# Two-layer graph kernel: x1 of 23 graphs turned by DRAM and VectorE, second layer run one graph later

## The edit

x1 of graphs 6 to 28 is stored to a DRAM scratch by ScalarE's queue, loaded back as 32x32 tiles by SyncE's queue (four transfers of 64 KB), and transposed by VectorE into the same PSUM bank that TensorE's transposes wrote. From iteration 8 on the second layer of a graph runs one iteration later (go and ag of k-3 in place of k-2), U runs two graphs ahead, and both halves of go stand together ahead of U. `x1t`, `g` and `y2` get two buffers and `at` five. The statistics of the second layer of graphs 6 to 30 come from sums accumulated by VectorE and squares accumulated by ScalarE, in place of VectorE's bn_stats. The small store of the scores is issued by ScalarE. The last iterations are put in a new order, with low halves of `at` by GpSimd, and the last but one result normalised by ScalarE.

```diff
+    DEEP = STEADY + 5
+    BY_DMA = DEEP + 2
+    TILED, TILED_END = DEEP - 2, GRAPHS - 3
+    SQUARES, SQUARES_END = TILED, GRAPHS - 1
...
-        at = sb("at", [P, 4, NB, N])
+        at = sb("at", [P, 5, NB, N])
...
 # sync
+            def load_x1_tiles(c):
+                if tiled(c):
+                    sp.wait_ge(s_x1[c % 2], x1_landed(c))
+                    if tiled(c - 2):
+                        sp.wait_ge(v_x1tiles, done_x1_tiles(c - 2))
+                    for t in range(TRANSFERS):
+                        sp.dma_start(x1s[t * TILE:(t + 1) * TILE, c % 2], x1_tiles[c % 2, t]).then_inc(s_x1s[c % 2], 16)
...
+            def deep_iteration(k):
+                spread_si(k + 1)
+                load_x1_tiles(k - 2)
+                load_x(k + 1)
+                load_adj_tiles(k + 4)
+                store(later(k, DEEP + 1, 3))
                 load_x_tiles(k + 6)
...
 # gpsimd
+            def deep_iteration(k):
+                low_e(k)
+                deviation_first(k - 1)
+                normalise_second(later(k, DEEP + 1, 3))
+                low_v(k)
+                add_bias(k)
+                low_xt(k + 3)
+                low_at(k - 1)
...
 # scalar
+            def store_x1(c):
+                if tiled(c):
+                    act.wait_ge(a_x1, done(c))
...
+                    act.dma_start(x1_out[c % 2], x1[:, c % 4]).then_inc(s_x1[c % 2], 16)
+            def second_squares(c):
+                if by_squares(c):
+                    act.wait_ge(v_y2, done(c))
...
+                    for b in range(NB):
+                        nc.scalar.activation(squares[:, b], y2[:, c % 2, b], ACT.Square, bias=sum2[:, c % 2, b:b + 1], scale=-float(D),
+                                             accum_out=squares2[:, c % 2, b:b + 1]).then_inc(a_squares, 1)
...
+            def deep_iteration(k):
+                high_x1(k - 3)
+                exponentials(k)
+                copy_xw(k)
+                high_at(k - 2)
+                high_e(k)
+                second_squares(k - 4)
+                high_g(k - 3, 0)
+                high_g(k - 3, 1)
+                score_sums(k + 2)
+                high_u(k + 2)
+                store_si(k + 2)
+                normalise_first(k - 1)
+                store_x1(k - 1)
+                high_v(k)
+                high_xt(k + 3)
...
 # vector
+                    if by_squares(c):
+                        for b in range(NB):
+                            last = nc.vector.scalar_tensor_tensor(y2[:, c % 2, b], ag_bank(c)[:, b, 0:D], 0.0, x1[:, c % 4, b],
+                                                                  ALU.max, ALU.add, accum_out=sum2[:, c % 2, b:b + 1])
...
+            def transpose_x1(c):
+                if tiled(c):
+                    dve.wait_ge(s_x1s[c % 2], x1_landed(c, TRANSFERS))
+                    nc.vector.transpose(ta_ps[:].rearrange("p d n -> p (d n)"),
+                                        x1s[:, c % 2].rearrange("p d q b -> p (d q b)")).then_inc(v_x1tiles, 1)
...
+            def deep_iteration(k):
+                transpose_x1(k - 3)
+                if k > DEEP + 1:
+                    degree_inverse(k - 4)
+                    aggregate(k - 4)
+                low_x1(k - 3)
+                if k > DEEP + 1:
+                    second_sum(k - 4)
+                edge_weights(k)
+                hops(k - 1)
+                first_sum(k - 1)
+                first_statistics(k - 1)
+                low_g(k - 3, 0)
+                transpose_adj(k + 2)
+                low_g(k - 3, 1)
+                transpose_x(k + 4)
+                low_u(k + 2)
+                row_inverse(k)
+                inner_hop(k)
...
 # tensor
-                ag_product(k - 2)
-                transpose_x1(k - 1)
...
+            def first_deep_iteration(k):
+                vh_product(k)
+                ev_product(k - 1)
+                u_product(k + 1)
+                eu_product(k)
+                u_product(k + 2)
+                broadcast_si(k + 1)
+
+            def deep_iteration(k):
+                vh_product(k)
+                ev_product(k - 1)
+                go_product(k - 3, 0)
+                go_product(k - 3, 1)
+                u_product(k + 2)
+                eu_product(k)
+                ag_product(k - 3)
...
             vh_product(LAST)
             ev_product(LAST - 1)
             eu_product(LAST)
+            transpose_x1(LAST - 2)
+            go_product(LAST - 3, 0)
+            go_product(LAST - 3, 1)
+            ev_product(LAST)
+            ag_product(LAST - 3)
+            transpose_x1(LAST - 1)
             go_product(LAST - 2, 0)
             go_product(LAST - 2, 1)
-            ev_product(LAST)
-            transpose_x1(LAST - 1)
-            ag_product(LAST - 2)
             go_product(LAST - 1, 0)
             go_product(LAST - 1, 1)
+            ag_product(LAST - 2)
             transpose_x1(LAST)
             ag_product(LAST - 1)
```

More of the change, by code:

```diff
@@ L50, in si_landed, with by_squares, done_squares, done_mv2 @@
         return 16 * ((c - BY_DMA) // 2 + 1)
+    def by_squares(c):
+        return SQUARES <= c < SQUARES_END
+    def done_squares(c):
+        return NB * (c - SQUARES + 1)
+    def done_mv2(c):
+        return (c + 1) if c < SQUARES else (SQUARES + c - SQUARES_END + 1)
+    def x1_landed(c, transfers=1):
+        return 16 * transfers * ((c - TILED) // 2 + 1)
+    def done_x1_tiles(c):
+        return (c - TILED + 1)
+    def done_x1t(c):
+        return (c + 1) if c < TILED else (TILED + c - TILED_END + 1)
     def done_tiled(c):
@@ L127, in go_bank @@
         def go_bank(c):
-            return {LAST - 1: u_ps, LAST: vh_ps}.get(c, go_ps)
+            return {LAST - 2: u_ps, LAST: vh_ps}.get(c, go_ps)
         def ag_bank(c):
-            return {LAST - 1: u_ps}.get(c, go_ps)
+            return {LAST - 2: u_ps, LAST: u_ps}.get(c, go_ps)
         s_x = [sem(f"s_x{i}") for i in range(2)]
@@ L135, in build @@
         s_adj = [sem(f"s_adj{i}") for i in range(2)]
+        s_x1 = [sem(f"s_x1{i}") for i in range(2)]
+        s_x1s = [sem(f"s_x1s{i}") for i in range(2)]
         s_res = [sem(f"s_res{i}") for i in range(2)]
@@ L240, in _ @@
             load_adj_tiles(6)
-            for k in range(STEADY, LAST):
+            for k in range(STEADY, DEEP):
                 iteration(k)
-            store(LAST - 3)
-            store(LAST - 2)
-            store(LAST - 1)
+            for k in range(DEEP, LAST):
+                deep_iteration(k)
+            for c in range(LAST - 4, LAST):
+                store(c)
             for b in range(NB):
@@ L265, in _ @@
                 nc.gpsimd.memset(u_lo[:, slot, :, D:D + ONES].bitcast(f32), 0.0).then_inc(g_ones, 1)
[L266 to L268 removed]
+            for slot in range(2):
+                nc.gpsimd.memset(g_hi[:, slot, :, D:D + ONES].bitcast(f32), 1.0).then_inc(g_ones, 1)
+                nc.gpsimd.memset(g_lo[:, slot, :, D:D + ONES].bitcast(f32), 0.0).then_inc(g_ones, 1)
+            gp.wait_ge(g_half, 4)
             def low(dst, src, hi, finished):
@@ L329, in normalise_second @@
                 if here(c):
-                    gp.wait_ge(v_mv2, done(c))
                     if here(c - 2):
                         gp.wait_ge(s_res[c % 2], landed(c - 2))
-                    deviation(1, mv2)
+                    if here(c - 1):
+                        gp.wait_ge(g_res, done(c - 1))
+                    if by_squares(c):
+                        gp.wait_ge(a_squares, done_squares(c))
+                        last = deviation_of_squares(c)
+                    else:
+                        gp.wait_ge(v_mv2, done_mv2(c))
+                        last = deviation(1, mv2)
+                    if c == LAST - 1:
+                        last.then_inc(g_shift, 1)
+                        return
                     gp.drain()
                     for b in range(NB):
-                        last = nc.gpsimd.tensor_scalar(res[:, c % 2, b], y2[:, b], ln_rstd[:, 1, b:b + 1],
+                        last = nc.gpsimd.tensor_scalar(res[:, c % 2, b], y2[:, c % 2, b], ln_rstd[:, 1, b:b + 1],
                                                        ln_shift[:, 1, b:b + 1], ALU.mult, ALU.add)
@@ L371, in _ @@
             low_at(2)
-            for k in range(STEADY, TAIL):
+            for k in range(STEADY, DEEP):
                 iteration(k)
[L374 to L383, removed]
+            for k in range(DEEP, LAST):
+                deep_iteration(k)
             add_bias(LAST)
             deviation_first(LAST - 1)
+            normalise_second(LAST - 4)
             low_at(LAST - 1)
+            deviation_first(LAST)
             normalise_second(LAST - 3)
-            deviation_first(LAST)
+            low_at(LAST)
             normalise_second(LAST - 2)
@@ L574, in _ @@
             high_x1(1)
-            for k in range(STEADY, TAIL):
+            for k in range(STEADY, DEEP):
                 iteration(k)
+            first_deep_iteration(DEEP)
```

(114 more changed lines are left out.)

229 lines of the change are left out of this document (115 added, 114 removed).

## The program it belongs to

```python
# layer 0 (x: 256x256, A = adj: 256x256)
Xw = x @ Wv + bv;  sj = Xw @ aw[:256];  si = Xw @ aw[256:]
alpha = A * exp(leaky_relu(sj[None, :] + si[:, None] + ab, 0.2))
T = alpha / (alpha.sum(-1) + 1e-12)
H = x@Wk[0]+bk[0] + (T@x)@Wk[1]+bk[1] + (T@T@x)@Wk[2]+bk[2]
x1 = layernorm(x + relu(H))
# layer 1
agg = (A @ x1) / max(A.sum(-1), 1e-6)
out = layernorm(x1 + relu(concat([x1, agg]) @ W.T))
```

## The kernel as it stood

| what | before |
|---|---|
| time, median of 3 | 409.9 us |
| the profiled execution's own time | 410.48 us |
| its span | 408.7 us |
| TensorE (PE) busy | 395.1 us, 97% |
| VectorE (DVE) busy | 334.8 us, 82% |
| GpSimd (POOL) busy | 307.0 us, 75% |
| ScalarE (ACT) busy | 270.1 us, 66% |
| HBM read, written | 29.50 MB, 8.41 MB |
| DMA packets, under 512 B | 157120, 136211 |
| chain that ended last, share on PE | 83% |
| granted TensorE clock, mean | 0.997 |

### One profiled run, no edit

The page is one execution under the profiler, slowest core; times in us unless marked ns, Lnnn a source line. Parts: engine busy times, 40 slices in busy tenths (PEclk is TensorE's granted clock), DMA queues, the critical chain, the costliest instruction groups (busy, mean ns, idle before and its releaser), DMA issues.

```text
span 408.7 us, 8113 instructions
## 1 busy us (share of the span) xinstructions
PE 395.1 (97%) x2491; PEld 352.5 (86%) x2491; DVE 334.8 (82%) x895; ACT 270.1 (66%) x555; POOL 307.0 (75%) x490
## 2 busy tenths in 40 slices
PE   7999999999999999999999999999999999999983
PEld 4888999888899999889989988999998889888772
DVE  3588888689888888888888889888888888887886
ACT  3657678476777667677766677776667677766541
POOL 1146687788888888888888888888888888876463
PEclk9999999999999999999999999999999999999998
DMA  7755455155545545545345455445445634321002
GB/s 187 140 90 107 79 114 112 33 113 115 92 92 94 113 91 106 116 87 121 82 104 94 104 111 113 91 94 115 77 106 107 116 68 92 63 56 37 26 27 77
DMA packets 157120, 38.44 MB, mean 94 GB/s; under 512 B 136211, under 2 KB 156820, under 8 KB 157078
## 3 DMA queue, kind: packets, MB, share of 16 engines
q1 hardware_dynamic: 156656, 37.67, 45.5%
q10 hardware_dynamic: 422, 0.27, 0.2%
HBM read 29.50 MB, written 8.41 MB: 93 GB/s over the span
## 4 chain that ended last, share of the span: by engine, by line
PE 83%; issue 4%; POOL 3%; POOLq 3%; ACT 3%; DVE 2%; DMA 1%; ACTq 0%
PE vh_ps L953 30%; PE go_ps L953 29%; PE u_ps L953 11%; PE e_ps L953 10%; PE ta_ps L961 4%; POOLq L279 1%; DMA wv<-in_L_gnn_Wv 1%; POOLq L277 1%; POOL xw L320 1%; POOL res L336 1%; ACT x L491 1%; ACT xw L429 0%; ACT z L419 0%; DVE score_scratch L624 0%; DVE et L722 0%
## 5 line engine op out<-in xcount | busy, mean ns | idle before, releaser
L468 ACT ACTIVATE xwx<-go_ps 128x256 f32<-128x256 f32 x60 | 23.1, 384 | 50.3 <-PE go_ps L953 50.1
L271 POOL TENSOR_TENSOR v_lo<-v,v_hi 128x512 fp32r<-128x512 f32 x30 | 39.0, 1301 | 18.3 <-ACT v_hi L396 18.2
L278 POOL TENSOR_TENSOR ln_rstd<-ln_var,minus_half 128x2 f32<-128x2 f32 x63 | 44.4, 704 | 9.0
L645 DVE BATCH_NORM_STATS2 bn<-y 128x6 f32<-128x256 f32 x126 | 47.1, 416 | 1.0
L320 POOL TENSOR_TENSOR xw<-xw,bias 128x512 f32<-128x512 f32 x32 | 41.8, 1305 | 3.7 <-ACT xw L429 3.7
L953 PE MATMUL vh_ps<-w_lo,xt_hi 128*128 128x512 f32 x128 | 43.4, 420 | 0.3 <-DVE v L801 0.3
L271 POOL TENSOR_TENSOR xt_lo<-xt,xt_hi 128x512 fp32r<-128x512 f32 x30 | 38.9, 1299 | 4.9 <-ACT xt_hi L396 4.9
L617 DVE TENSOR_TENSOR u_lo<-u_ps,u_hi 128x512 fp32r<-128x512 f32 x32 | 22.0, 687 | 24.9 <-ACT u_hi L396 24.9
L271 POOL TENSOR_TENSOR at_lo<-at,at_hi 128x512 fp32r<-128x512 f32 x31 | 40.2, 1297 | 1.8 <-ACT at_hi L396 1.8
L953 PE MATMUL vh_ps<-w_hi,xt_lo 128*128 128x512 f32 x128 | 40.2, 395 | 0.0
L953 PE MATMUL vh_ps<-w_hi,xt_hi 128*128 128x512 f32 x128 | 40.2, 394 | 0.0
(11 more groups left out here) (159 smaller groups left out, 1214.9 us busy)
## 6 DMA issues: line engine op xcount, KB each, us to landing
x<-in_x SPq DMA_DIRECT2D x32, 256.0 KB, 2.8
adjs<-in_adj SPq DMA_DIRECT2D x128, 64.0 KB, 3.2
result<-res SPq DMA_DIRECT2D x31, 256.0 KB, 3.8
xs<-in_x SPq DMA_DIRECT2D x120, 64.0 KB, 2.9
si_all<-si_rows SPq DMA_DIRECT2D x25, 128.0 KB, 4.0
wk<-in_L_gnn_Wk SPq DMA_DIRECT2D x3, 256.0 KB, 5.2
wcat<-in_L_gnn_W SPq DMA_DIRECT2D x1, 512.0 KB, 4.5
si_rows<-scores SPq DMA_DIRECT2D x25, 1.0 KB, 3.8
```

The lines of the kernel that those rows point to most:

```text
L271: nc.gpsimd.tensor_tensor(dst, src, hi.bitcast(f32), ALU.subtract).then_inc(finished, 1)
L278: nc.gpsimd.tensor_tensor(ln_rstd[:, layer], ln_var[:, layer], minus_half[:], ALU.pow)
L468: nc.scalar.activation(xwx[:, c % 2, b], go_bank(c)[:, b, D:2 * D], ACT.Copy)
L645: nc.vector.bn_stats(bn[:, b], y[:, b])
```

## On the chip

Change in run time: +3.6%.

The changed kernel takes 423.2 us (422.25 to 426.83) against 409.8 us: 1.036 times the time before, 95% interval 1.033 to 1.038. It is 13 us slower; the forecast had been 403.5 us.

The account below looks back on a forecast made before the run. The prediction took TensorE to bound the kernel where the change acts (60.00 us busy in 60 us from 200 to 260 us). Sum: 409.9 - 4.6 - 1.8 = 403.5 us, between 399.5 and 408.3.

Parts of the forecast that it names:

- The step that failed: Store of x1 to DRAM and loading back: claimed to have most of an iteration to land, with no time given.
- Its own way to the other side: VectorE's queue, or SyncE's with third 64 KB loads, falls behind 0.6 us a graph; about 413 us; slower had chance 0.09.
- The steady gain: TensorE without x1's transposes: 0.43 us leaves per graph, a wait of about 0.23 returns; 0.2 us a graph, 4.6 over 23.
- the handover from v to vh: Between v's end and the start of vh on TensorE: estimated at 0.1 us, part of the 0.23 us wait per graph.
- VectorE's room: VectorE's work stays nearly equal; at 51.29 of 60 us busy, the shorter period leaves it little room.
- The end: Last 39 us, TensorE busy 29.43: one more second layer, kept back, fills part of the gaps, gaining about 1.8 us.

## Looking back

### Why the prediction was wrong

**The main cause.** Through DRAM the tiles of x1 came too late, again and again. In the profile VectorE waited for them in six iterations, 18.5 us in all. These iterations were 13.8 us longer than the others, and TensorE waited behind them, 10.7 us at the go products. With TensorE's transposes put back and all else kept, no iteration was long and the kernel took 412.6 us, 10.5 us less than with the way through DRAM. Most of what is left lies in the one iteration in which the pipeline gets deeper: with a better order there as well, the kernel took 409.1 us.

**The step that failed.** The prediction said that the way through DRAM has most of an iteration to land, and put no time on it. It needs all of one. In an iteration where all went well, VectorE asked for the tiles 12.35 us after the store of x1 was issued. SyncE issued the first load 7.0 us after the store, the last of the four 2.0 us later, and that one landed within 3.4 us: 12.4 us. In a late iteration the same steps took 7.15, about 2.3 and 5.7 us, 15.1 us in all, against 12.5. The forecast did not add up this chain, nor ask what SyncE would be doing at that time. Its own way to the other side, SyncE's queue with a third set of 64 KB loads falling behind by 0.6 us a graph, is close to what happened. But the queue did not fall behind graph by graph: 13.8 us over 23 graphs are 0.6 us a graph only by chance, for they fell on six iterations, 0.9 to 3.9 us each. Nor do the 413 us given for that case follow from it: 23 x 0.6 = 13.8 us on top of the forecast are 417.3 us.

**What makes them late.** In each of the six late iterations the slowest of the four loads took 4.5 to 6.7 us to land, where in all others from graph 8 on it took at most 3.6 us. With no slack in the chain VectorE waits for most of what is beyond that. Why one load lands late no run shows, and no single transfer is to blame. Each relief won much of the loss back: x's tiles behind x1's in SyncE's order, 9.9 us; three of SyncE's transfers issued by ScalarE, 10 to 11 us; no dependency of load on store, about 8 us; the store left out as well, 13.3 us. And none was safe: with no store at all and a better order in the iteration where the pipeline gets deeper, the profiled execution had five late tiles again. The share of time that the DMA engines work between 260 and 307 us, where all these kernels run undisturbed, is 0.49 before, 0.51 with TensorE's transposes, 0.65 without the store, and 0.81 in the changed kernel. The page "DMA: Bandwidth & Descriptors" of the Trainium skill, section "Issuing engines are not separate DMA queues", says that transfers issued by different engines run on the same 16 DMA engines and that a second issuer saves only the time to issue. The trace agrees on the first: moving three transfers left the sum of both queues' shares at 63.9%, against 62.3%. What was saved in issue time and order was still worth 10 to 11 us, so here the place in SyncE's queue counted. How much of the lateness is that queue and how much the engines is not settled.

**The second loss, not in the sum.** The forecast had no term for the switch to the deeper pipeline, iteration 8, from which on the second layer runs a graph later. There the broadcast of the scores waits for the low half of U of graph 10. VectorE makes it from the high half, and ScalarE makes that only after a normalisation that waits 3.35 us for GpSimd. TensorE stood for 3.9 us, and the granted clock was 0.76 in the four microseconds of that wait and 0.50, which is 1.2 GHz of 2.4, in the next four. Reordering the steps of that one iteration (the broadcast ahead of U, the normalisation and the store behind the high halves) took the kernel with TensorE's transposes from 412.6 to 409.1 us, with the clock at 1.00 through that stretch. So the order of the switch was worth 3.5 us there. In the changed kernel the stretch from v of graph 7 to v of graph 9 took 8.8 us more than before for the same work. The better order won 5.0 us of it (28.16 us against 23.20 in a variant with that order), 1.45 us are the U product that the kernel before paid in iteration 5, and some 2.4 us stay unexplained. Nor does the whole kernel get all of it back: with the better order and the tile loads of all but two graphs dropped, the time was 409.35 us, and in its profiled execution the tiles of graph 7 were then 5.0 us late.

**The steady gain: right in kind, a little low.** The forecast said that the transposes hide a wait for v, and that only part of their 0.43 us comes back, 0.2 us a graph. Undisturbed iterations went from 11.80 to 11.52 us, 0.28 us. The term that was off is the handover from v to vh, put at 0.1 us; vh starts 0.05 us after v's end. With TensorE's transposes kept the iteration is 11.78 us, so 0.26 us of the gain are the transposes' and 0.02 us come from the rest of the change.

**VectorE's room: right.** The forecast kept its work nearly equal. Its busy time in an undisturbed stretch rises from 40.30 to 40.84 us of 47.2, and the iterations there take 11.52 us.

**The end: too high.** Forecast 1.8 us of gain. From v of graph 30 on, the span grew by 3.4 us, of which 4.2 us are the products put off, so the new end gave 0.8 us. The forecast set against the end's gaps 2.8 us in which TensorE's transposes wait for x1. That number is of the whole span: the last 39 us hold 1.5 us of it. At the new end that wait is gone.

**A gain not seen.** In the kernel before U got its lead of two graphs in iteration 5, which took 14.88 us. With that step moved to iteration 8 the iteration takes 11.98 us, and v of graph 7 comes 3.6 us earlier. Of that 1.45 us are the U product, paid again at iteration 8, and 1.1 us lie ahead of v of graph 0 and may be chance, as that stretch varied by 1.2 us between variants of the changed kernel.

**The sum as measured**, in spans: -3.6 (start) + 8.8 (switch) + 13.8 (late tiles) - 6.5 (steady) - 0.8 (end) = 11.7 us. Forecast: -4.6 (steady) - 1.8 (end).

### What to carry to other kernels

A round trip through DRAM is a chain, not a transfer: add the store's landing, the issuer's remaining queue, the issue time of all pieces and the slowest landing, at the load the changed kernel will have, and compare it with the moment the consumer asks; here 12.4 to 15.1 us stood against 12.4 to 12.5. When work leaves a saturated engine, ask what the shorter period demands of a queue that was half free: between 200 and 307 us SyncE waited 29.1 us in all before and 1.4 us after. And a change in pipeline depth has a price of its own in the one iteration where the order changes; read that iteration apart.

### What the runs showed of the hardware

- The issue of a transfer is not a constant. Four 64 KB tile loads took 2.61 us on SyncE when nothing held them, and up to 5.44 us in the changed kernel; one store of 256 KB took 0.37 to 3.06 us.
- With four equal loads issued back to back, the landing ran from 3.0 to 5.7 us in one iteration, and VectorE has to wait for the slowest. Over the changed kernel's 92 such loads it ran from 2.3 to 6.7 us, with a median of 3.0.
- Kernels with the tile loads of x1 differed more from execution to execution: 408.27 to 416.03 us in ten executions without the store and with the better switch, against 408.47 to 409.44 us with TensorE's transposes and the same switch.
- A TensorE wait of 3.9 us was followed by a granted clock of 0.50 for a stretch of 4 us, in which two 128x512 matmuls took 1.05 us where they take 0.62 at a granted clock of 1.00: the wait cost more than its own length.
- VectorE's transpose of 128x512 into PSUM took 0.72 us, against 0.70 us into SBUF.
